# Four layers on one core: stages cut in halves with a signal each, PSUM handed out by banks, new orders on every engine

**Profile.** How to read it: one execution, slowest core, us unless ns; L and a number is a source line. 1 busy time by engine, 2 the same in 40 slices (tenths; PEclk the granted TensorE clock), 3 DMA queues, 4 the chain that set the end, 5 groups by cost and what they waited for, 6 DMA issues and landing times.

```text
span 419.3 us, 6016 instructions
## 1 busy us (share of the span) xinstructions
PE 382.8 (91%) x2368; PEld 307.2 (73%) x2368; DVE 247.3 (59%) x288; ACT 163.7 (39%) x223; POOL 125.9 (30%) x115
## 2 busy tenths in 40 slices
PE   3999797698789979999899999999999999889895
PEld 1568593695666567566668889988899888878784
DVE  4937928929486954475357654555555545454443
ACT  1373317448663665236513323322233212321220
POOL 7540103020210005202402545533444422533420
PEclk9999799699989999999999999999999999999999
DMA  7993107205303920660000000000000010000012
GB/s 221 316 343 114 50 2 164 82 0 119 77 2 103 152 43 2 124 73 0 2 0 2 0 2 0 2 0 2 0 2 0 2 50 2 0 2 0 0 52 100
DMA packets 25387, 23.09 MB, mean 55 GB/s; under 512 B 9488, under 2 KB 20624, under 8 KB 25360
## 3 DMA queue, kind: packets, MB, share of 16 engines
q1 hardware_dynamic: 24688, 22.69, 21.7%
q10 hardware_dynamic: 672, 0.02, 0.1%
HBM read 13.00 MB, written 3.15 MB: 39 GB/s over the span
## 4 chain that ended last, share of the span: by engine, by line
PE 81%; DVE 6%; ACT 4%; issue 4%; POOL 3%; DMA 1%; SPq 0%; ACTq 0%; DVEq 0%; POOLq 0%
PE slot L480 78%; POOL p_lo L909 3%; DVE shift L1096 2%; DMA x_in<-in_xT 1%; ACT probT L821 1%; DVE points L1167 1%; ACT p_hi L861 1%; PE slot L584 1%; DVE p_full L1156 1%; PE slot L592 1%; PE slot L607 1%; ACT L821 1%; DVE mix L1054 0%; DVE top L1001 0%; ACT q_hi L766 0%
## 5 line engine op out<-in xcount | busy, mean ns | idle before, releaser
L909 POOL TENSOR_TENSOR p_lo<-p_full,p_hi 128x512 fp32r<-128x512 f32 x64 | 91.4, 1450 | 191.4 <-ACT p_hi L861 191.4
L1161 DVE TENSOR_TENSOR u_lo<-slot,u_hi 128x1024 fp32r<-128x1024 f32 x32 | 39.1, 1223 | 48.5 <-ACT u_hi L870 48.5
L1167 DVE SCALAR_TENSOR_TENSOR points<-slot,points 128x1024 f32<-128x1024 f32 x32 | 39.2, 1224 | 47.8 <-PE slot L480 47.7
L480 PE MATMUL slot<-adj,u_hi 128*128 128x512 f32 x256 | 64.9, 397 | 0.0
L480 PE MATMUL slot<-adj,u_lo 128*128 128x512 f32 x256 | 64.8, 397 | 0.0
L870 ACT ACTIVATE u_hi<-slot 128x1024 fp32r<-128x1024 f32 x32 | 32.8, 1026 | 78.7 <-PE slot L480 78.7
L861 ACT ACTIVATE p_hi<-p_full 128x1024 fp32r<-128x1024 f32 x32 | 33.8, 1055 | 68.7 <-DVE p_full L1156 68.7
L480 PEld LDWEIGHTS slot<-adj,u_lo 128*128 128x128 f32 x256 | 48.4, 189 | 11.3
L480 PE MATMUL slot<-fs_hi,p_hi 128*128 128x256 f32 x256 | 52.1, 285 | 4.2 <-POOL p_lo L909 4.1
L480 PEld LDWEIGHTS slot<-adj,u_hi 128*128 128x128 f32 x256 | 47.1, 189 | 9.6
L480 PE MATMUL slot<-fs_lo,p_hi 128*128 128x256 f32 x256 | 51.3, 282 | 0.0
(11 more groups left out here) (130 smaller groups left out, 496.6 us busy)
## 6 DMA issues: line engine op xcount, KB each, us to landing
q_stack<-q_hi SPq DMA_DIRECT2D x32, 128.0 KB, 3.0
x_in<-in_xT SPq DMA_DIRECT2D x4, 512.0 KB, 4.8
q_stack<-q_lo SPq DMA_DIRECT2D x16, 128.0 KB, 3.6
out_points<-points SPq DMA_DIRECT2D x4, 512.0 KB, 2.8
loraB_raw<-in_lora_BT SPq DMA_DIRECT2D x1, 1024.0 KB, 8.0
wk<-in_WkT SPq DMA_DIRECT2D x1, 1024.0 KB, 11.2
wq_raw<-in_WqT SPq DMA_DIRECT2D x1, 1024.0 KB, 11.5
wv<-in_WvT SPq DMA_DIRECT2D x1, 1024.0 KB, 11.8
```

The costliest lines, as they stand in the source:

```text
L480: return pe.matmul(dst, lhsT, rhs, start=start, stop=stop, skip_group_check=True)
L909: pool.tensor_tensor(lo[:, cut], full[:, cut], hi[:, cut].bitcast(F32), ALU.subtract)\
L1161: dve.tensor_tensor(u_lo[:, n % 2].rearrange("p m o -> p (m o)"), psum[slot_of["wp", b, i]][:], u_hi[:, n % 2].rearrange("p m o -> p (m o) ...
L1167: dve.scalar_tensor_tensor(pts, psum[slot_of["sp", b, i]][:], 1.0 / (TOPK + 1), pts, ALU.mult, ALU.add).then_inc(points_ready, 1)
```

**Old kernel.**

- time, median of 3: 421.96 us (421.28 to 422.11)
- the profiled execution's own time: 420.99 us
- its span in the profile: 419.3 us
- VectorE busy: 247.3 us (59%)
- ScalarE busy: 163.7 us (39%)
- GpSimd busy: 125.9 us (30%)
- share of the chain that ended last on TensorE: 81%

**Task.**

```python
def _L0_xattn_ref(x, lora_A, lora_B, router_W, router_b):
    w = jax.nn.softmax(jnp.einsum('bsh,nh->bsn', x, router_W) + router_b, axis=-1)
    a_sum = jnp.einsum('bsh,arh->bsr', x, lora_A)
    y = jnp.einsum('bsr,nhr->bsnh', a_sum, lora_B)
    out = x + (32.0 / 64) * jnp.einsum('bsn,bsnh->bsh', w, y)
    return jnp.nan_to_num(out, nan=0.0, posinf=10000.0, neginf=-10000.0)

def _L1_xattn_ref(...):   # NH = 32 heads of 16
    Q = (hidden_states @ Wq.T + bq)   # K, V: the same from vision_features
    scores = where(mask, einsum('blhd,bvhd->bhlv', Q, K) / sqrt(16), -inf)
    ctx = jnp.einsum('bhlv,bvhd->blhd', softmax(scores), Vv).reshape(B, L, H)
    x = hidden_states + ctx @ Wo.T + bo
    return (x - mu) / jnp.sqrt(var + 1e-05) * ln_g + ln_b

def _L2_xattn_ref(xyz, points, w_center, w_neighbor):   # and _L3_: the same
    idx = _knn_indices(xyz, 8)            # 8 nearest of the 512 columns
    for i in range(4):
        p = where(points >= 0, points, 0.01 * points)
        c = jnp.einsum('oi,bin->bon', w_center[i], p)
        gn = jnp.einsum('oi,bikn->bokn', w_neighbor[i], _group_point(p, idx_t))
        points = (c + gn.sum(axis=2)) / 9.0 + points
    return points

x = _L0_xattn_ref(x, ctx_4096, lora_B, router_W, router_b)      # x: (4, 256, 512)
x = _L1_xattn_ref(x, ctx_4096, mask, Wq, bq, ..., ln_g, ln_b)   # ctx_4096: (4, 64, 512)
x = _L2_xattn_ref(ctx_4096, x, fside, fside)                    # fside: (4, 256, 256)
x = _L3_xattn_ref(ctx_4096, x, fside, fside)
```

**Modification.**

- The stages' outputs are cut into halves. A half has a bank of PSUM (512 words) and a signal of its own, and the operations on ScalarE, VectorE and GpSimd work on 512 columns each. PSUM is handed out in eight banks.
- A graph unit is eight TensorE steps: `wa`, `wb`, `wc`, `wd` in place of `wp`, and `ga`, `gb`, `gc`, `gd` in place of `sp`. The number of products is the same; in `wa` and `wb` the two products with the same rounded points follow one another. `p_full` has four half buffers in place of two whole ones. The update and the query are three steps each (`ua`, `ub`, `uc`; `qa`, `qb`, `qc`), and the output product is three (`oa`, `ob`, `oc`).
- The range guard (`nan`) is four operations in place of five, on 512 columns each.
- x is loaded in two halves, the square of the coordinates is read from the first copy and the second one's load falls away, the filler of `k_stack` is written by GpSimd, and the result is stored in halves.
- 14 products on the identity stand ahead of TensorE's first step.
- The orders of all engines are new: among others, `adjT2`, `adjT3` and the distances of batch 3 now stand among the graph units, and the first graph units of batch 0 stand ahead of the attention of batches 2 and 3.

```diff
-SLOTS = 4
-SLOT = 1024
+BANKS = 8
+BANK = 512
+WARM_UP = 14
...
-lora0:0 dist0_0:1 router0:2 dist0_1:3 keys:0 lora1:1 mixed0:3 values:2 router1:0 update0:1 adjT0:3 mixed1:2
...
-wp0_2:2 norm3:3 wp1_0:1 sp0_2:3 out3 wp0_3:2 sp1_0:1 wp2_0:3 sp0_3:0 wp3_0:2 sp2_0:1 wp1_1:0 sp3_0:3 sp1_1:2 wp0_4:1
-wp2_1:0 sp0_4:3 sp2_1:2 wp1_2:1 wp3_1:0 sp1_2:3 sp3_1:2 wp2_2:1 wp0_5:0 sp2_2:3 sp0_5:2 wp1_3:1 wp3_2:0 sp1_3:3
...
-sp1_7:2 wp2_7:1 wp3_7:0 sp2_7:3 sp3_7:2
+lora0:0 dist0_0:1 dist0_1:0 dist0_2:2 dist0_3:3 router0:4 keys:6,7 mixed0:0,1 lora1:2 adjT0:4,5 router1:2 dist1_0:3
+ua0:0,6 dist1_1:1 ub0 mixed1:7,2 dist1_2:3 uc0 dist1_3:0 values:4,5 qa0:0,1 ua1:2,3 qb0 ub1 qc0 sc0_0:4,5 uc1
...
+gb3_6 wd2_7 gc3_6 ga2_7:1,2 gd3_6 gb2_7 wa0_7:0,3,1 gc2_7 wb0_7 gd2_7 wc0_7 wa3_7:1,4,0 wd0_7 wb3_7 ga0_7:0,2 wc3_7
+gb0_7 wd3_7 ga3_7:3,5 gc0_7 gb3_7 gd0_7 gc3_7 gd3_7
...
+        def bank(kind, b, i=0, part=0):
+
+            k = banks_of[kind, b, i][part]
+            return psum[k // 2][:, (k % 2) * BANK:(k % 2 + 1) * BANK]
+
+        def both_banks(kind, b, i=0):
+
+            return psum[banks_of[kind, b, i][0] // 2]
...
-                load(x_in[b % 2][:], xT.rearrange("(c p) (b s) -> b p c s", p=P, b=B)[b], f"x{b}")
+                src = xT.rearrange("(c p) (b s) -> b p c s", p=P, b=B)[b]
+                for c in range(0, KC, 2):
+                    load(x_in[b % 2][:, c:c + 2], src[:, c:c + 2], f"x{b}_{c // 2}")
             def load_xyz(b):
                 load(xyz[b][0:V, :], ctx[b], f"xyz{b}")
                 load(xyz_n[b][0:V, :], ctx[b], f"xyz{b}")
-                load(xyz_n[b][V:P, :], ctx[b], f"xyz{b}")
...
-            for n in range(B):
-
-                b = [b for b, k in steps_by_kind["pt"] if k == UNITS - 1][n]
-                after(sp, points_ready, "pt", b, UNITS - 1)
-                sp.dma_start(out[b].rearrange("(c p) n -> p c n", p=P), points[:, b]).then_inc(stored, 16)
-            sp.wait_ge(stored, 16 * B)
+            for b, i in steps_by_kind["pt"]:
+                if i // 2 == UNITS - 1:
+                    after(sp, points_ready, "pt", b, i)
+                    sp.dma_start(out[b, P * (i % 2):P * (i % 2 + 1), :], points[:, b, i % 2]).then_inc(stored, 16)
+            sp.wait_ge(stored, 2 * 16 * B)
...
-            def split_product(ps, w_hi, w_lo, y_hi, y_lo):
-
-                for c in range(KC):
+            def split_products(ps, w_hi, w_lo, y_hi, y_lo, rows, cols):
+
+                for c in cols:
                     for step, (w, y) in enumerate(((w_hi, y_hi), (w_lo, y_hi), (w_hi, y_lo))):
-                        for k in range(KC):
-                            last = mm(ps[:, c * S:(c + 1) * S], w[:, k, c * P:(c + 1) * P], y[:, k, :],
-                                      step == 0 and k == 0, step == 2 and k == KC - 1)
+                        for k in rows:
+                            last = mm(ps(c), w[:, k, c * P:(c + 1) * P], y[:, k, :], step == k == 0 and c % 2 == 0,
+                                      step == 2 and k == KC - 1)
                 return last
...
+            pe.wait_ge(idents, 1)
+            warm = psum[pe_steps[0][3][0] // 2]
+            for n in range(WARM_UP):
+                mm(warm[:, 0:P], ident[:], ident[:], True, True)
...
+                elif kind == "ua":
+                    after(pe, mixT_lo_ready, "ml", b, 0)
                     pe.wait_ge(loraB_lo_ready, KC)
-                    split_product(ps, loraB_hi, loraB_lo, mixT_hi, mixT_lo).then_inc(update_done, 1)
-                elif kind == "query":
-                    after(pe, x1_lo_ready, "xl", b)
+                    split_products(cols_of("ua", b), loraB_hi, loraB_lo, mixT_hi, mixT_lo, (0, 1), range(KC))\
+                        .then_inc(update_first, 1)
+                elif kind == "ub":
+                    after(pe, mixT_lo_ready, "ml", b, 1)
+                    split_products(cols_of("ua", b), loraB_hi, loraB_lo, mixT_hi, mixT_lo, (2, 3), (0, 1))\
+                        .then_inc(update_half, 1)
+                elif kind == "uc":
+                    split_products(cols_of("ua", b), loraB_hi, loraB_lo, mixT_hi, mixT_lo, (2, 3), (2, 3))\
+                        .then_inc(update_done, 1)
...
-                elif kind == "wp":
-                    after(pe, p_hi_ready, "ph", b, i)
-                    after(pe, p_lo_ready, "pl", b, i, each=2)
+                        for k in (0, 1):
+                            mm(bank("rows", b, 0, t), attT[:, k, t * P:(t + 1) * P], wo[:, k, :], False, False)
+                elif kind in ("ob", "oc"):
+                    t = 0 if kind == "ob" else 1
+                    after(pe, att_ready, "dv", b, 1)
+                    for k in (2, 3):
+                        last = mm(bank("rows", b, 0, t), attT[:, k, t * P:(t + 1) * P], wo[:, k, :], False, k == KC - 1)
+                    last.then_inc(half_output if t == 0 else output_done, 1)
+                elif kind == "wa":
+                    after(pe, p_hi_ready, "ph", b, 2 * i)
                     pe.wait_ge(fs_lo_ready, 1)
-                    blk = i % NBLK
+                    cols = cols_of("wa", b, i)
                     for m in range(KC):
-                        dst = ps[:, m * S:(m + 1) * S]
-                        for step, (pp, ww) in enumerate(((p_hi[b], fs_hi), (p_lo[b], fs_hi), (p_hi[b], fs_lo))):
-                            for k in range(ST):
-                                last = mm(dst, pp[:, k * H + m * P:k * H + (m + 1) * P], ww[:, blk, k, :],
-                                          step == 0 and k == 0, step == 2 and k == ST - 1)
-                    last.then_inc(wp_done, 1)
-                elif kind == "sp":
-                    after(pe, adj_ready, "diag", b)
-                    half = nth["wp", b, i] % 2
-                    for uu, ready, name in ((u_hi, u_hi_ready, "uh"), (u_lo, u_lo_ready, "ul")):
-                        after(pe, ready, name, b, i)
-                        for o in range(ST):
-                            for m in range(KC):
-                                last = mm(ps[:, o * H:(o + 1) * H], uu[:, half, m, o * P:(o + 1) * P],
-                                          adj[:, b, m, :], uu is u_hi and m == 0, uu is u_lo and m == KC - 1)
-                    last.then_inc(spread_done, 1)
+                        for ww in (fs_hi, fs_lo):
+                            mm(cols(m), p_hi[b][:, m * P:(m + 1) * P], ww[:, i % NBLK, 0, :],
+                               ww is fs_hi and m % 2 == 0, False)
+                elif kind == "wb":
+                    after(pe, p_lo_ready, "pl", b, 2 * i)
+                    after(pe, p_hi_ready, "ph", b, 2 * i + 1)
+                    cols = cols_of("wa", b, i)
+                    for m in range(KC):
+                        mm(cols(m), p_lo[b][:, m * P:(m + 1) * P], fs_hi[:, i % NBLK, 0, :], False, False)
+                    for m in range(KC):
+                        for ww in (fs_hi, fs_lo):
+                            mm(cols(m), p_hi[b][:, H + m * P:H + (m + 1) * P], ww[:, i % NBLK, 1, :], False, False)
+                elif kind in ("wc", "wd"):
+                    after(pe, p_lo_ready, "pl", b, 2 * i + 1)
+                    cols = cols_of("wa", b, i)
+                    for m in (0, 1) if kind == "wc" else (2, 3):
+                        last = mm(cols(m), p_lo[b][:, H + m * P:H + (m + 1) * P], fs_hi[:, i % NBLK, 1, :], False, True)
+                    last.then_inc(wp_half if kind == "wc" else wp_done, 1)
+                elif kind in ("ga", "gb"):
+                    if kind == "ga":
+                        after(pe, adj_ready, "diag", b)
+                    after(pe, u_hi_ready, "uh", b, 2 * i + (kind == "gb"))
+                    for o in range(ST):
+                        for m in (0, 1) if kind == "ga" else (2, 3):
+                            mm(bank("ga", b, i, o), u_hi[:, u_buf[b, i], m, o * P:(o + 1) * P], adj[:, b, m, :],
+                               m == 0, False)
+                elif kind in ("gc", "gd"):
+                    o = 0 if kind == "gc" else 1
+                    after(pe, u_lo_ready, "ul", b, 2 * i)
+                    after(pe, u_lo_ready, "ul", b, 2 * i + 1)
+                    for m in range(KC):
+                        last = mm(bank("ga", b, i, o), u_lo[:, u_buf[b, i], m, o * P:(o + 1) * P],
+                                  adj[:, b, m, :], False, m == KC - 1)
+                    last.then_inc(spread_half if kind == "gc" else spread_done, 1)
...
-                    low_part(p_lo[b][:], p_full[:, nth["lk", b, i] % 2, :], p_hi[b][:], 2, p_lo_ready)
+                    cut = slice((i % 2) * H, (i % 2 + 1) * H)
+                    low_part(p_lo[b][:, cut], p_full[:, p_buf[b, i]], p_hi[b][:, cut], 1, p_lo_ready)
...
-                    raw, y = flat(x_in[b % 2]), flat(x1)
-                    after(dve, raw_ready, "raw", b)
+                    raw, y, held = half_of(x_in[b % 2], i), half_of(x1, i), scratch[:, i * H:(i + 1) * H]
```

(127 more changed lines are left out.)

384 lines of the change are left out of this document (206 added, 178 removed).

**Estimate beforehand.** TensorE was taken to bound the kernel, 382.8 of 419.3 us busy. Gains of 12 early idle, 3.5 late waits, 1 start, 1 end and 3.5 cold stretches sum to 21 us: 421.96 - 21 = 401 us, range 393 to 411.

**After the run.** New time over old: 0.945, so faster.

| | before | after |
|---|---|---|
| time, median | 421.62 us (419.20 to 422.11) | 396.35 us (395.15 to 396.70) |
| ratio | | 0.945 (95% interval 0.9405 to 0.9495) |
| span of the profiled execution | 419.3 us | 394.4 us |

The kernel is 25.3 us faster. The time lies in the predicted range of 393 to 411 us, 4.65 us under the predicted 401.

What follows compares the result with a forecast made beforehand.

Steps and rivals of the forecast that it cites:

- That no product goes away, and only idle time and slow stretches can be won: On TensorE, whole kernel: the change removes no products, so it can only close 36.5 us idle time and cold stretches.
- Idle time in the early batches: TensorE's idle time before 204 us, in the early batches' dependence chains: 12 us expected back.
- Late waits on the residual from GpSimd: Four TensorE waits of 1.1 us before graph products, said to lie behind 354 us: 3.5 us expected back.
- The end: Behind TensorE's last product, 4.5 us idle with points step and store: 1 us expected back from storing halves.
- The start: Before TensorE's first product, 7.2 us idle: 1 us expected back from loading x in halves.
- the slow stretches: Slow products at the start (about 2.5 us) and behind the 44 us pause (2.8 us): 3.5 us expected back.
- The feared case: In the 32 graph units: more signals add one 1.1 us wait each, 35 us, giving 436 us; slower had chance 0.04.

Runs made afterwards that it cites:

- the first group: The first of two groups of follow-up timing runs, covering four kernels; the unchanged kernel before, timed anew beside them, took 418.47 us.

**Why the prediction was right, and where one of its terms was too small.**

**The main cause.** The kernel is faster because a consumer may begin on the first half of its input. With the orders of before, halves with early signals took 403.63 us where the kernel before took 418.47 (ratio 0.960). The same kernel, in which the steps of the mixing, update and query chain, of the output product and of the graph units wait for both halves of what another engine hands them, took 418.74 us beside 420.21 (ratio 0.997, interval 0.994 to 1.000). So the early signals carry about 3.7% (0.997 to 0.960), some 15 us. The shorter range guard, the spared coordinate load, the banks, the halved operations and the halved stores together bring nothing measurable without them.

**The new orders** bring the rest, 403.63 to 395.94 us in the same group of runs (without the identity products in the latter), about 8 us. With the orders of before TensorE still waited 3.49 us and 2.46 us at 69 and 72 us; in the changed kernel no wait is longer than 1.6 us. These lists need the early signals. Given to kernels without them they do harm: 491.10 us in the old code (there with slots handed out by a simple rule), and 486.68 us in the new code when only the graph units waited for whole inputs. What other lists, made for whole inputs, could bring was not tried.

**That no product goes away, and only idle time and slow stretches can be won**, held. From the products for the keys (at 16 us) to the end TensorE's idle time fell from 28.3 to 11.3 us and its busy time from 374.7 to 367.5 us. With early signals and the orders of before these were 20.0 and 367.2 us. With the same code waiting for both halves they were 27.6 and 374.9 us, as before. So the signals took 8.3 us of idle and all of the busy time, the new orders the other 8.7 us of idle time.

**Idle time in the early batches, 12 us expected**, from graph units moved forward among the attention stages and from shorter hand-overs. The 17.0 us less idle time contain 3.4 of late waits and 1.4 at the end; 12.2 are left for this term. Both reasons count, and the orders more: with early signals in the orders of before it is 3.5 us, and the new orders bring the other 8.7.

**Late waits on the residual from GpSimd, 3.5 us expected for four.** Only three of the four waits are late, 1.11, 1.10 and 1.23 us; the fourth is 0.64 us at 204.39 us. All went, and the three gave 3.4 us. **The end, 1 us expected:** 1.4 us, 4.5 to 3.1 from the start of the last points step.

**The start, 1 us expected from loading x in halves:** 0.7 us, but not by that path. Without the identity products the first product of the changed kernel did begin a microsecond sooner (6.18 instead of 7.21 us). It leads nowhere, as the products for the keys wait for the load of their weights, `wk`: they began when it had landed, 11.2 us after its issue in the profile before, and 9.9, 10.1 and 10.8 us in three profiles with the new loads. These scatter as much as the 0.7 us, so what the loads brought stays open, and that the number is near the expected one is luck.

**The term that was mis-sized is the slow stretches: 3.5 us expected, about 6.5 us measured.** The prediction named the products at the start and one stretch behind the pause at 44 us. Two things were wrong with it. First, the start is not worth anything: identity products ahead of the kernel before made its first products quick (3.69 to 1.95 us), and it took 419.59 us beside 418.47. The time went into waiting for the coordinates (1.38 us) and for the load of `wk` (1.44 us). Taken out of the changed kernel they changed nothing either, 395.94 beside 396.35 us. Second, there were three stretches and not the one. In the profile before, the second and the third have these rows:

```profile
77.48 1.94 PE L592 MATMUL slot<-ident,mix 128*128 128x128 f32 x8 [2.27 <-DVE mix L1054]
...
123.01 1.06 PE L480 MATMUL slot<-mixT_hi,loraB_hi 128*128 128x256 f32 x4
```

At 77.48 us, behind pauses of 3.76 and 2.27 us, eight transposes took 1.94 us that take 1.07 in the changed kernel. At 123.01 us groups of four products took 1.06 instead of 0.64 us; this stretch began at 121.5 us, behind pauses of 2.33, 1.18, 0.40 and 0.39 us with products between them. The same trace by windows (TensorE's busy time first, its granted clock third from the end):

```profile
46.25:53.25 7.00, 6.25 (x29) 6.29 (x30) 6.86 (x14) 2.29 (x5) 0.00 (x0) 0.51 0.23 75
73.67:80.50 6.83, 3.61 (x16) 3.19 (x17) 6.63 (x13) 4.42 (x10) 0.00 (x0) 0.50 0.37 112
121.00:124.75 3.75, 3.64 (x15) 3.23 (x16) 3.54 (x4) 3.50 (x6) 0.00 (x0) 0.56 0.00 0
```

Busy time by the share of the clock that was missing gives 3.1, 1.8 and 1.6 us, 6.5 in all (an estimate from these rows). Early signals in the orders of before left one of the three, worth 2.1 us. By slices of a fortieth of the span, in tenths, the granted clock shows the same three before (7, 6 and 8), the one at the start not:

```profile
PEclk9999799699989999999999999999999999999999
```

and none in the profile after:

```profile
PEclk9999999999999999999999999999999999999999
```

So a pause can be paid twice, once as idle time and once as products at the lower of TensorE's two rates (1.2 instead of 2.4 GHz) behind it. Not every pause is: behind 1.68 us, at 44 us with early signals in the orders of before, no product was slow. The Trainium skill says in "TensorE: Matmul & The Clock Gate", Part 1, that the clock is gated by how busy TensorE has recently been and takes two values only; by that rule shorter pauses should raise the mean granted clock, and this case's traces agree: 0.979 before, 0.999 after, and 0.967 with the halves when the steps waited for both again (0.967 to 0.980 over its ten runs).

The scatter of the kernel before goes with this price. Twelve of its thirteen runs in the first group lie between 416.60 us (clock 0.990) and 422.53 us (0.975). By an estimate, 0.015 less clock is 3% of the time at half rate, 12.6 us, and costs half of that, 6.3 us; the difference is 5.9. The changed kernel's four runs lie between 395.15 and 396.70 us, at 0.995 to 1.000.

**The feared case, a wait of 1.1 us in each of the 32 units for the many more signals (436 us), did not come.** Between 200 and 360 us TensorE is busy all the time in the changed kernel. More waits in its list cost nothing that shows while what they wait for is already there. What the case missed is where the danger lies: the new lists leave at most 1.4 us of other products between the two parts of a unit (2.9 or 3.7 before; estimates from the lists), so TensorE has too little else to do when halves come late, 486.68 us.

**A remainder stays open.** Of the 7.2 us of busy time that went, the slow stretches are 6.5; the rest is the sum of a gain and a loss that the prediction did not name. The gain: a graph unit took 6.53 us of TensorE's time in the steady stage with the halves in the orders of before (sixteen products at 0.228 us each and 24 at 0.12), where it took 6.61 before, some 2 us over the stage. With the same code waiting for both halves, eight products with the neighbour matrix begin 1.81 us after the eight before them as well (1.87 in the kernel before), so it isn't the early signals; which part of the new code brings it no run isolated. The loss is told in the last section.

**What to carry to other kernels.**

Where one engine bounds a kernel and idles only at hand-overs, cut the tiles between the engines and signal each part, so that the consumer begins early. Here operations on 512 instead of 1024 columns cost little (0.69 us against half of 1.22). Cutting without the earlier wait brought nothing here, and an order is made for its signals: search the order after they are in place, and don't judge an order with coarser signals. When counting what pauses cost, read the row of the granted clock beside the idle time, and look for what a faster start would run into (here a weight load) before valuing it.

**What the hardware showed.**

Behind an f32 product with unrounded operands (two records each) the next group of products on rounded operands takes about 0.4 us longer. In the changed kernel, on TensorE's timeline:

```profile
200.16 1.49 PE L537 MATMUL slot<-adj,u_hi 128*128 128x512 f32 x4
201.49 1.88 PE L537 MATMUL slot<-wo,attT 128*128 128x512 f32 x4
202.81 1.50 PE L537 MATMUL slot<-adj,u_hi 128*128 128x512 f32 x4
...
255.25 1.07 PE L537 MATMUL slot<-adj,u_hi 128*128 128x512 f32 x4
```

Four products with `adj` take 1.49 or 1.50 us right behind the output product's, and 1.07 us behind others of their own kind. So interleaving the output product with graph units, as the new orders do, is not free. Busy time from the keys on is 367.5 us with the new orders and 367.2 with the old, although one slow stretch of 2.1 us went with the old ones; such switches are a likely place for the difference, but no run isolated them.

VectorE's leaky relu takes 0.69 us, and here 1.81 us while GpSimd works on its residual:

```profile
361.77 0.69 DVE L1257 SCALAR_TENSOR_TENSOR p_full<-points 128x512 f32<-128x512 f32 x1
...
363.20 1.29 POOL L1018 TENSOR_TENSOR p_lo<-p_full,p_hi 128x512 fp32r<-128x512 f32 x1 [4.70 <-ACT p_hi L969]
363.23 1.81 DVE L1257 SCALAR_TENSOR_TENSOR p_full<-points 128x512 f32<-128x512 f32 x1
```

It took 0.95 us on average in the changed kernel and 0.74 with the halves and the old orders. The Trainium skill says in "SBUF — State Buffer", under "SBUF: two separate sides", that VectorE with two inputs in SBUF and GpSimd lock each other out of a shared pair of ports for a whole instruction. The trace agrees: 1.81 us is about GpSimd's 1.29 us and what is left of 0.69. VectorE's addition to the points, which reads one input from PSUM, stays at 0.69 us. TensorE did not wait for it in the graph stage.
